# Expert weights loaded in eight pieces, and GpSimd's pass reordered with a drain before the scatter

## What was changed

SyncE loads each half of an expert's weights as four transfers of 768 float32 in each partition, where it was one of 3,072; the first expert's likewise. The semaphore counts follow; a half is still announced as a whole. In GpSimd's loop the wait for the gathered rows and gates (and the copy of the gates) now comes before the scatter, followed by the wait for the last scatter, an increment of a semaphore that nothing waits for, and a drain. One more drain stands ahead of the first gathers of gates, behind a wait for the fourth early gather of rows.

```diff
--- before.py
+++ after.py
@@ -353,9 +353,9 @@
 
         @block.sync
         def _(sp):
-            def half(h):
-
-                return slice(h * PPH * PW, (h + 1) * PPH * PW)
+            def piece(q):
+
+                return slice(q * PW, (q + 1) * PW)
 
 
             x_tiles = x.rearrange("(t p) d -> p t d", p=P)
@@ -388,12 +388,12 @@
                     sp.dma_start(id_sb[:, 2 * GW:T], id_rows[:, 2 * GW:T]).then_inc(hot_more_in, 16)
                     sp.dma_start(x_tr[:, 1:NXT], x_groups[:, 1:NXT]).then_inc(x_tr_dma[1], 16)
                 if g == 2:
-                    for h in range(HALVES):
-                        sp.dma_start(staged[:, half(h)], moe_w[0, :, half(h)]).then_inc(stage_dma, 16)
+                    for q in range(NPC):
+                        sp.dma_start(staged[:, piece(q)], moe_w[0, :, piece(q)]).then_inc(stage_dma, 16)
                     sp.wait_ge(x_tr_dma[1], 16)
                     sp.sem_inc(x_tr_ready, NXT - 1)
                 if g == 3:
-                    sp.wait_ge(stage_dma, 16 * HALVES)
+                    sp.wait_ge(stage_dma, 16 * NPC)
                     sp.sem_inc(stage_ready, HALVES)
 
             sp.dma_start(out[0:T, :], x).then_inc(out_init, 16)
@@ -411,9 +411,10 @@
             def load_half(e, h):
 
                 sp.wait_ge(lo_split, e * NPC + (h + 1) * PPH - NPC)
-                sp.dma_start(staged[:, half(h)], moe_w[ds(e, 1), :, half(h)].rearrange("a p n -> p (a n)"))\
-                    .then_inc(stage_dma, 16)
-                sp.wait_ge(stage_dma, e * (16 * HALVES) + 16 * (h + 1))
+                for q in range(h * PPH, (h + 1) * PPH):
+                    sp.dma_start(staged[:, piece(q)], moe_w[ds(e, 1), :, piece(q)].rearrange("a p n -> p (a n)"))\
+                        .then_inc(stage_dma, 16)
+                sp.wait_ge(stage_dma, e * (16 * NPC) + 16 * PPH * (h + 1))
                 sp.sem_inc(stage_ready, 1)
 
             with sp.Fori(0, NG - NXT) as g:
@@ -622,6 +623,9 @@
                 pool.tensor_copy(slot_gate[:, ds(s, 1)], gate_next[:]).then_inc(slot_gate_ready, 1)
 
 
+            pool.wait_ge(first_gather[EARLY - 1], 16)
+            pool.drain()
+
             pool.wait_ge(gates_stored, 16)
             for s in range(EARLY - 1):
                 gather_gate(slot_gate[:, s:s + 1], early_gate_at[:, s:s + 1], early_gate_in)
@@ -677,8 +681,11 @@
             scatter(EARLY)
             with pool.Fori(EARLY + 1, ahead) as s:
                 gather_slot(s + 3)
+                gathered(s + 3)
+                pool.wait_ge(scattered, s * 16)
+                pool.sem_inc(pool_held, 1)
+                pool.drain()
                 scatter(s)
-                gathered(s + 3)
             for i in range(2):
                 pool.wait_ge(y_ready, ahead + (i + 2))
                 pool.wait_ge(end_copied, 1)
```

## The program it belongs to

```python
logits = jnp.einsum('bth,eh->bte', x, router_w) + router_b
topv, topi = jax.lax.top_k(logits, 2)
gates = jax.nn.softmax(topv, axis=-1)
def body(acc, inputs):                     # one of 8 experts
    e, gw, uw, dw = inputs
    w = jnp.sum(gates * (topi == e), axis=-1)
    h = silu(jnp.einsum('bth,fh->btf', x, gw)) * jnp.einsum('bth,fh->btf', x, uw)
    y = jnp.einsum('btf,hf->bth', h, dw)
    return (acc + y * w[..., None], None)
```

## Baseline

| | us |
|---|---|
| median time (3 runs) | 462.59 |
| time of the profiled execution | 458.27 |
| its span | 456.4 |
| TensorE matmul busy | 407.3 (89%) |
| VectorE busy | 302.8 (66%) |
| GpSimd busy | 264.5 (58%) |
| ScalarE busy | 256.4 (56%) |

### One profiled run, no edit

How to read it: one execution, slowest core, us unless ns; L and a number is a source line. 1 busy time by engine, 2 the same in 40 slices (tenths; PEclk the granted TensorE clock), 3 DMA queues, 4 the chain that set the end, 5 groups by cost and what they waited for, 6 DMA issues and landing times.

```text
span 456.4 us, 15502 instructions
## 1 busy us (share of the span) xinstructions
PE 407.3 (89%) x5084; PEld 369.5 (81%) x5085; DVE 302.8 (66%) x775; ACT 256.4 (56%) x564; POOL 264.5 (58%) x338
## 2 busy tenths in 40 slices
PE   2878899999999998983999999998999998999990
PEld 2356687777779887983999999997999997999990
DVE  2798888888868985660766666665667667454450
ACT  2633554445866445661767666665667675454540
POOL 6876754555465244626576676575576677545551
PEclk9999999999999999997999999999999999999996
DMA  7998262110442405252534543552443521111211
GB/s 240 366 348 318 69 222 70 46 46 24 161 144 89 142 19 164 36 161 35 172 69 133 166 117 92 161 156 53 161 118 89 161 35 35 24 33 35 35 25 22
DMA packets 21249, 52.35 MB, mean 115 GB/s; under 512 B 6038, under 2 KB 14614, under 8 KB 19132
## 3 DMA queue, kind: packets, MB, share of 16 engines
q1 hardware_dynamic: 12028, 38.56, 24.7%
q0 software_dynamic: 9200, 13.53, 14.4%
HBM read 45.32 MB, written 8.98 MB: 119 GB/s over the span
## 4 chain that ended last, share of the span: by engine, by line
PE 51%; DVE 15%; issue 12%; DMA 9%; POOL 6%; ACT 2%; DVEq 1%; SPq 1%; ACTq 1%; POOLq 0%
PE bank L1662 32%; PE bank L1682 14%; DVE area_n L1044 2%; DMA w_lo<-in_mlp_rows 2%; DMA out<-area_n,scatter_i 2%; POOL rstd L451 2%; DMA out<-area_n,idx_now 2%; PE bank L1577 1%; DMA rows_of<-c_rows,idx_next 1%; PE bank L1616 1%; ACT area_n L704 1%; DVE w_hi L1079 1%; DVE stats L1054 1%; DVE area_h L1357 1%; DVE area_n L1048 1%
## 5 line engine op out<-in xcount | busy, mean ns | idle before, releaser
L1662 PE MATMUL bank<-area_h,w_hi 128*128 128x128 f16 x2240 | 192.6, 220 | 6.5 <-issue 3.4
L1662 PEld LDWEIGHTS bank<-area_h,w_hi 128*128 128x128 f16 x2240 | 150.1, 98 | 10.2 <-issue 8.1
L1662 PE MATMUL bank<-area_h,w_lo 128*128 128x128 f16 x1120 | 154.4, 220 | 0.0
L1357 DVE SCALAR_TENSOR_TENSOR area_h<-bank,area_h 128x256 f32<-128x256 f32 x140 | 59.3, 424 | 96.4 <-PE bank L1662 78.5
L1682 PE MATMUL bank<-w_hi,area_h 128*128 128x256 f16 x560 | 98.2, 273 | 1.3 <-DVE area_h L1362 1.2
L1662 PEld LDWEIGHTS bank<-area_h,w_lo 128*128 128x128 f16 x1120 | 86.5, 98 | 0.0
L852 ACT ACTIVATE area_h<-bank 128x256 f32<-128x256 f32 x140 | 53.6, 383 | 57.5 <-PE bank L1662 47.3
L1682 PE MATMUL bank<-w_lo,area_h 128*128 128x256 f16 x280 | 76.3, 273 | 0.0
L859 ACT ACTIVATE area_h<-area_h 128x256 f16<-128x256 f32 x140 | 58.1, 415 | 18.5 <-DVE area_h L1357 17.5
L1117 DVE SCALAR_TENSOR_TENSOR w_lo<-staged,w_hi (+1 forms) x64 | 59.7, 967 | 8.3 <-ACT w_hi L747 5.6
L650 POOL DMA_INDIRECT out<-area_n,idx_now x29 | 49.2, 1698 | 25.2 <-POOL area_n L644 16.3
(11 more groups left out here) (226 smaller groups left out, 598.8 us busy)
## 6 DMA issues: line engine op xcount, KB each, us to landing
staged<-in_moe_w SPq DMA_DIRECT2D x16, 1536.0 KB
c_rows<-w_lo SPq DMA_DIRECT2D x8, 256.0 KB, 2.2
area_h<-in_x SPq DMA_DIRECT2D x1, 1536.0 KB, 13.7
area_x<-in_x_cols SPq DMA_DIRECT2D x5, 256.0 KB, 2.7
w_hi<-in_mlp_w SPq DMA_DIRECT2D x1, 768.0 KB
w_lo<-in_int_w SPq DMA_DIRECT2D x1, 768.0 KB, 11.5
area_x<-in_x_cols SPq DMA_DIRECT2D x1, 768.0 KB, 14.2
w_hi<-in_id_rows SPq DMA_DIRECT2D x1, 576.0 KB, 16.3
```

The source lines that it names most:

```text
L1357: v.scalar_tensor_tensor(hidden[:, q, :], ps_up[q], H_SCALE / W_SCALE, silu_g[:, q, :], ALU.mult, ALU.mult).then_inc(hidden_done, 1)
L1662: last = mm(ps[:, f * P:(f + 1) * P], part[:, col:col + P], x_t[:, xp * KC + k, :], start=(i == 0), stop=(i == 3 * KC - 1))
```

## Timing with the edit

Slower: a run takes 10.3% more time than it did.

| | before | after |
|---|---|---|
| median time, us | 462.33 | 509.87 |
| lowest and highest, us | 461.19 to 463.34 | 506.62 to 510.67 |
| time of the profiled execution, us | 458.27 | 506.62 |
| its span, us | 456.4 | 504.7 |
| TensorE matmul busy, us | 407.3 (89%) | 424.0 (84%) |

The changed kernel takes 1.103 times as long as the one before, 95% interval 1.099 to 1.107. Both kernels issue the same TensorE work; what has changed is who waits. The next lines are the page after: the chain that ended last, and then the groups of GpSimd's gate copy and of the turning of the gathered rows.

A forecast was written before the change was run, and what follows sets the result against it. The prediction took TensorE to bound the expert stage. From 462.6 us it took away 8, added 1 of TensorE waits and 2.6 at the end, giving 458 us, range 451 to 468.

The forecast's parts named there:

- a late gather of one early slot: Gather of one slot's gates, landing 4.85 us later than the previous slot's, beside a weight load; TensorE's 9.0 us wait follows.
- a second late gather: In an earlier slot, a gather said to be held 3.6 us in the same way, beside a load of weights.
- short elements: Weight packets of 3 KB instead of 12 KB, said to leave a quarter of the gather's delay; 7 to 8 us gained.
- a pass in the new order: GpSimd's loop pass with the scatter behind the gather: 8.05 us and the drain, about 8.3, against 8.2 of a slot.
- passes beside a load: GpSimd's loop passes while weights load: 1 to 2 us more each, with 1 us of TensorE waits counted in all.
- lag some 4 us: Slack in the loop: rows announced about 3 us after their gather, so GpSimd may lag some 4 us before TensorE waits.
- the tail: End of the kernel: last looped scatter 5.5 us after its gather instead of 3.86, plus lag: 1.6 plus 1 us.
- a rival: Slower ending if the drain costs 0.7 us or more: 28 passes 0.6 to 0.8 us too long, about 467 us; chance 0.32.

## Looking back

### Why the prediction was wrong

The forecast was 458 us, from 462.6 before, and the kernel took 509.87. The main cause: GpSimd now waits in each pass of its loop for the gather it has just issued, before it issues the scatter. A pass that was 8.3 us on average became 9.0 us, and 12.6 us in 9 of 27 passes, where a 1.5 MB burst of weights was in flight; TensorE's work on a slot takes about 8.2 us (before, two row gathers that TensorE released lay 8.13 us apart), so GpSimd bounds the loop instead of TensorE. Of the 51.3 us that the loop grew, some 38 are in the nine long passes and 13 in the other 18. With the wait put back behind the scatter and everything else left in, the kernel took 472.9 us; with the loop's drain alone taken out, 500.9 us; with only the pieces changed, 460.3 us. The last two differ by the new order and the drain ahead of the loop, and by 40.6 us.

- **Forecast: a late gather of one early slot causes the 9.0 us wait of TensorE, and with a second late gather, short elements take 7 to 8 us of it away.** Wrong. With the pieces alone the longest wait for rows was 7.1 us, and the time did not move (460.3 us, interval 0.990 to 1.004). Two assumptions failed. The short elements were to leave a quarter of the delay; issue to copy of the gates went from 6.6 to 4.7 us only, against 2.4 with no load in flight, which leaves more than half. And the other late gather was counted at 3.6 us, GpSimd's whole idle time ahead of that copy, of which 1.4 us is also there in a slot without a load. It was not what its scatter waited for either. After the change its gates were there at 178.29 us, and the scatter still began at 182.09, behind a further 3.37 us of idle time; before it had begun at 181.33.
- **Forecast: a pass in the new order takes 8.05 us and the drain, about 8.3.** The way of reckoning was right and the size was off. Passes beside no load mostly took 8.6 to 9.2 us, three of them 9.6 to 10.3. The gap that holds the drain is 0.49 us, and the copy of the next gather's indices, behind the scatter, takes 0.75 to 1.3 us. The 18 passes beside no load averaged 9.0 us, 0.7 above the forecast; over 27 passes that is 19 us. The forecast should have priced that case as likely, since it said itself that there was no room.
- **Forecast: passes beside a load take 1 to 2 us more, and TensorE waits 1 us in all for late rows.** This is the step that failed. Those passes take 3.6 us more than the others (12.6 against 9.0), and TensorE waited 39.5 us for gathered rows. The forecast had a gather that was 4.85 us late beside a load, and took short elements to leave a quarter of that. It did not ask where the loads would fall. Before, the loop's loads came 4 to 5 us behind the row gather. In the changed kernel seven of the nine long passes have their load 0.13 to 0.15 us behind it, the others 1.3 and 1.9 us. So a meeting that before came only ahead of the loop now came in every third pass, and the new order put its whole length on the path. Even the forecast's own 1 to 2 us, in some nine passes that had no room, were more than the 1 us it counted.
- **Forecast: GpSimd can lag some 4 us before TensorE waits, and TensorE's own waits let it catch up.** The size of this buffer was not measured, but a buffer is spent once: 27 passes were on average 1.9 us longer (51.3 us in all).
- **Forecast: the tail costs 2.6 us.** Near for the part it reckoned: from the last row gather to the last of the closing scatters it was 13.2 us before and 16.3 after, 3.1 more. What comes behind that scatter's start shrank from 9.2 to 4.4 us of the span, so the whole tail was 1.7 us shorter. In the traces of all eight kernels this end is 4.4 to 4.5 us with the loop's drain in and 9.0 to 9.4 us without it; why stays open.
- **Forecast, as a rival: it ends slower, near 467 us, if the drain costs 0.7 us or more, through passes 0.6 to 0.8 us too long.** It came out slower, but not for that reason. The loop's drain is worth 9.0 us (509.9 less 500.9), and the gap that holds it is 0.49 us, under the 0.7. The wait for the landed gather is worth 37.0 with that drain in. The excess of a pass without a load was about as this rival had it (9.0 us against TensorE's 8.2), and it was the long passes that it left out.

The burst itself was tested by cutting each weight load to an eighth. The changed kernel gained 36.5 us by it and the kernel with only the pieces 7.6. The difference, 29 us, is what the burst costs only together with the new order and its drains. Without the burst the new order and the drains still cost 20.6 us (473.4 against 452.8).

Why the loads fall on the gather is read from the trace and was not tested alone. In the changed kernel the copy of indices ahead of a row gather (237.85 us, 0.90 us long) lies beside VectorE's split of two weight pieces, which runs from 237.75 to 239.58 us. Behind a scatter and beside no split this copy mostly takes 0.75 to 0.81 us; beside one, 0.81 to 1.29. The row gather is issued at 239.62, 0.87 us behind the end of the copy, and SyncE, which waits for that split, issues the load at 239.76. The Trainium skill says in "SBUF — State Buffer", section "Who interferes with whom", that a VectorE instruction with both inputs in SBUF contends with GpSimd's reads. The split reads `staged` and `w_hi`, and the trace agrees: the copy ends at 238.75 us, with the first of the two pieces, which take 1.83 us together.

How the DMA engines share is the other open step. The Trainium skill, in "DMA: Bandwidth & Descriptors", section "Queues, rings and completion order", states that each engine goes round the queues and drains a whole packet of one before it switches. By that rule a gather should pass a burst sooner when the elements are shorter. The trace agrees in part: 4.7 us instead of 6.6. In the loop the gates still came only when the burst had gone: in the pass from 218.39 us the DMA engines were full until about 224.6 us, and the copy of the gates began at 225.59.

### What to carry to other kernels

Before a wait is moved ahead of other work in a loop, write down the engine's pass with the full flight time in it, in the busiest stretch, and compare it with the pass of the engine that bounds the loop; a slack of a few microseconds is spent once, an excess is paid in every pass. Read flight times beside the transfers that could meet them, not only where they now happen to fall: a load that is harmless 4 us behind a gather cost 3.6 us a pass at 0.1 us behind it. Cutting the load into shorter elements was no cure here.

### What the runs showed of the hardware

- A drain on GpSimd took 0.36 us in most passes of the loop where both gathers had landed, and 1.67 us in the first, for which no cause was found. In the loop where the gates' gather had just been issued it left GpSimd idle 1.6 to 2.8 us in every pass.
- Two loops of GpSimd and SyncE, tied only through VectorE and TensorE, can settle in step. In the kernel with the new order alone the first three looped loads came 1.5 to 2.2 us behind the row gather, with passes of 12.3 to 13.4 us. From the fourth load on (2.5 us and more behind the gather) the passes with a load took 8.2 to 8.9. The four times of that kernel run from 482.4 to 516.6 us; only the fastest execution has a trace, so whether the others stayed longer in the bad step is not shown.
- TensorE's mean granted clock between the first and last looped gathers was 0.94 of full speed, and 0.99 before; its matmuls in that stretch took 238.8 us (3,306 records) instead of 217.0 (3,246). In the pass from 239.62 us TensorE worked 0.06 us between 242 and 244 us, and the granted clock was 0.52, 0.50 and 0.50 in the next three stretches of 2 us (0.50 is the level of 1.2 GHz), and 1.00 again from 252 us on. In the pass from 218.39 us, where it waited 1.5 us, the clock stayed at 1.00. This is not on the chain, where TensorE is 4%.
